# A graph kernel's first layer: sums in two column tiles of 64 features, and index words moved in 96 rows

### Which function is being tuned?

```python
# 6250 nodes, 64 features; 200000 edges (sorted by dst), two attribute rows e0, e1 of 64 each
zmax = jnp.max(z, axis=-1, keepdims=True)
q = GAMMA * zmax[src] * e1 + e0
sum_q = segment_sum(q, dst)
sum_ac = segment_sum(e1, dst)
z_new = BETA * z + (1 - BETA) * sum_q / (sum_ac + 1e-6)
x = layernorm(x + where(deg > 0, z_new, z))
# second layer: attention of 4 heads over the same edges, by dst, then
x = layernorm(x + attention(x) @ Wout)
```

### What does the change do?

The sums use two column tiles of 64 features instead of four of 32, with 24 and 48 moving columns. The loads of the index words take 96 rows in one transfer and each of the two other rows in a transfer of 16 pieces. The stores of the codes and of the turned destinations take 96 rows, and the two rows left in 8 pieces each. The counts waited for follow.

```diff
+            TM = TP_ // 16 * 16
+
+            def load_words(t, flat, done):
+                sp.dma_start(t[0:TM, :], flat[0:TM * RE].rearrange("(a b) -> a b", b=RE)).then_inc(done, 16)
+                for r in range(TM, TP_):
+                    n = RE if r < TP_ - 1 else LR
+                    sp.dma_start(t[r:r + 1, 0:n].rearrange("a (k e) -> a k e", k=16),
+                                 flat[r * RE:r * RE + n].rearrange("(a k e) -> a k e", a=1, k=16)).then_inc(done, 16)
+
             sp.wait_ge(s_init, 1)
-            sp.dma_start(src_raw[0:TP_ - 1, :], src[0:(TP_ - 1) * RE].rearrange("(a b) -> a b", b=RE)).then_inc(s_sall, 16)
-            sp.dma_start(src_raw[TP_ - 1:TP_, 0:LR], src[(TP_ - 1) * RE:E].rearrange("(a b) -> a b", b=LR)).then_inc(s_sall, 16)
-            sp.dma_start(dst_raw[0:TP_ - 1, :], dst[0:(TP_ - 1) * RE].rearrange("(a b) -> a b", b=RE)).then_inc(s_dall, 16)
-            sp.dma_start(dst_raw[TP_ - 1:TP_, 0:LR], dst[(TP_ - 1) * RE:E].rearrange("(a b) -> a b", b=LR)).then_inc(s_dall, 16)
+            load_words(src_raw, src, s_sall)
+            load_words(dst_raw, dst, s_dall)
...
             def put_codes(r, t, n):
                 sp.wait_ge(s_codes, n)
-                sp.dma_start(codes_dram[r, 0:EPAD].rearrange("(p e) -> p e", e=RE), t[:, :]).then_inc(s_coded, 16)
-                sp.dma_start(codes_dram[r, EPAD:EPAD + 4 * SC].rearrange("(p e) -> p e", e=RE), t[0:2, :]).then_inc(s_coded, 16)
+                sp.dma_start(codes_dram[r, 0:TM * RE].rearrange("(p e) -> p e", e=RE), t[0:TM, :]).then_inc(s_coded, 16)
+                for at, rows_ in ((TM * RE, t[TM:TP_, :]), (EPAD, t[0:2, :])):
+                    sp.dma_start(codes_dram[r, at:at + 2 * RE].rearrange("(p k e) -> p k e", p=2, k=8), rows_.rearrange("p (k e) -> p k e", k=8)).then_inc(s_coded, 16)
...
             sp.wait_ge(s_dstt, 1)
-            sp.dma_start(dst_turned.rearrange("(p e) -> p e", e=RE), dst_perm).then_inc(s_dsts, 16)
-            sp.wait_ge(s_dsts, 16)
+            sp.dma_start(dst_turned[0:TM * RE].rearrange("(p e) -> p e", e=RE), dst_perm[0:TM, :]).then_inc(s_dsts, 16)
+            sp.dma_start(dst_turned[TM * RE:EPAD].rearrange("(p k e) -> p k e", p=2, k=8), dst_perm[TM:TP_, :].rearrange("p (k e) -> p k e", k=8)).then_inc(s_dsts, 16)
+            sp.wait_ge(s_dsts, 32)
...
                 for j in range(SJ):
                     h, c = j // CPP, j % CPP
-                    for q in range(4):
-                        n = W if q < 2 else 2 * W
-                        last = pe.matmul(ps[q * QT:(q + 1) * QT, h * 2 * W:h * 2 * W + n], e_sb[slot][:, h, c, q * QT:(q + 1) * QT],
+                    for q in range(2):
+                        n = (q + 1) * W
+                        last = pe.matmul(ps[q * D:(q + 1) * D, h * 2 * W:h * 2 * W + n], e_sb[slot][:, h, c, q * D:(q + 1) * D],
                                          buf[:, j, 0:n], start=(c == 0), stop=(c == CPP - 1))
```

More of the change, by code:

```diff
@@ L59, in gnn_resnorm_kernel @@
     assert NS % UN == 0 and UN % S1 == 0 and UN % (4 * RQ) == 0 and 0 < TAIL <= P and (E - (NS - 1) * SC) % CPP == 0 and NC % CPP == 0
-    assert NS * SC == EPAD and 2 * TP_ == NS and (NCH - H2) % U2 == 0 and NBL > SB and E - FULL * CH > 0 and (E - FULL * CH) % CPP == 0 and 2 * W <= D and NS % 4 == 0
+    assert NS * SC == EPAD and 2 * TP_ == NS and (NCH - H2) % U2 == 0 and NBL > SB and E - FULL * CH > 0 and (E - FULL * CH) % CPP == 0 and 2 * W <= D and TP_ % 16 == 2 and NS % 4 == 0
     UG = -(-NB // 4)
@@ L343, in load_step @@
                     load_rows(g + (0 if i is None else i * (UN // 4)), g % RQ)
-            sp.wait_ge(s_coded, 96)
+            sp.wait_ge(s_coded, 144)
             sp.wait_ge(s_free, 1)
@@ L429, in _ @@
             pool.memset(ones[:, :], 1.0)
-            pool.wait_ge(s_coded, 96)
+            pool.wait_ge(s_coded, 144)
             pool.wait_ge(s_rel, 1)
@@ L555, in lanes_first @@
                 return t.rearrange("r (h j p) -> r h j p", h=2 * h, j=CPP)
-            dve.wait_ge(s_sall, 32)
+            dve.wait_ge(s_sall, 48)
             link(dve.tensor_scalar(lo_a, src_raw, 4, 7, ALU.logical_shift_right, ALU.bitwise_and))
@@ L569, in _ @@
             dve.sem_inc(s_codes, 1)
-            dve.wait_ge(s_dall, 32)
+            dve.wait_ge(s_dall, 48)
             link(dve.tensor_copy(dst_all, dst_raw))
@@ L786, in _ @@
             link(dve.memset(U[:, NW * P:(NW + 1) * P], 0.0))
-            dve.wait_ge(s_dsts, 16)
+            dve.wait_ge(s_dsts, 32)
             for u in range(UG):
@@ L1060, in keep_turned @@
                 act.copy(xt1[u % 2][0:rows_, 0:n], u_turn[u % 2][0:rows_, 0:n]).then_inc(s_xTc, 1)
-            act.wait_ge(s_dsts, 16)
+            act.wait_ge(s_dsts, 32)
             keep_turned(0)
```

### Where does the old version spend its time?

The page is one execution under the profiler, slowest core; times in us unless marked ns, Lnnn a source line. Parts: engine busy times, 40 slices in busy tenths (PEclk is TensorE's granted clock), DMA queues, the critical chain, the costliest instruction groups (busy, mean ns, idle before and its releaser), DMA issues.

```text
span 2891.3 us, 78363 instructions
## 1 busy us (share of the span) xinstructions
PE 2144.7 (74%) x25183; PEld 1557.5 (54%) x25184; DVE 1768.1 (61%) x6022; ACT 1310.4 (45%) x3789; POOL 1896.0 (66%) x2644
## 2 busy tenths in 40 slices
PE   0476776666878787878877878878787877778875
PEld 0365665555746555545545555545565545555554
DVE  2676666676775655555556655655555555656568
ACT  0344333343364444444545544545444444545443
POOL 1355554455677777777777777777777777777750
PEclk9978777787675766676567666776656677776577
DMA  1455555455212122221222212222122221222111
GB/s 43 136 176 178 165 161 164 157 176 165 62 31 43 33 43 44 43 43 36 43 43 43 44 36 43 44 43 43 37 43 43 43 43 36 43 43 43 36 20 24
DMA packets 175709, 197.71 MB, mean 68 GB/s; under 512 B 95155, under 2 KB 97891, under 8 KB 173217
## 3 DMA queue, kind: packets, MB, share of 16 engines
q1 hardware_dynamic: 125030, 138.90, 16.8%
q0 software_dynamic: 50048, 51.35, 9.6%
HBM read 184.87 MB, written 5.25 MB: 66 GB/s over the span
## 4 chain that ended last, share of the span: by engine, by line
POOL 33%; PE 25%; issue 21%; DVE 9%; DMA 6%; SPq 3%; DVEq 1%; ACT 1%; ACTq 0%; POOLq 0%
POOL XS L518 32%; DMA XS<-x_dram,dst_bs 6%; PE psN L1234 3%; PE psS L1397 3%; PE psV L1356 3%; PE psM L1356 3%; PE psX L1225 2%; PE psM L1234 2%; PE psV L1225 2%; PE psT L1351 2%; DVE zm L685 1%; POOL XS L441 1%; DVE O L806 1%; PE psX L1346 1%; PE psN L1346 1%
## 5 line engine op out<-in xcount | busy, mean ns | idle before, releaser
L518 POOL DMA_INDIRECT XS<-x_dram,dst_bs x1564 | 1492.1, 954 | 487.9 <-issue 445.6
L803 DVE SCALAR_TENSOR_TENSOR l_st<-l_st,alpha,rsum 64x1 f32 x782 | 169.5, 217 | 552.7 <-PE psV L1356 279.7
L1397 PE MATMUL psS<-XT,Ubuf 96*128 96x512 f32 x522 | 417.1, 894 | 18.7 <-ACT Ubuf L1084 18.4
L875 DVE TENSOR_REDUCE rmax<-psS 128x1 f32<-128x512 f32 x391 | 270.2, 691 | 39.6 <-issue 16.2
L1356 PEld LDWEIGHTS psV<-XS,PT 128*128 128x128 f32 x1568 | 285.0, 271 | 1.4 <-ACT PT L1133 1.2
L1356 PE MATMUL psV<-XS,PT 128*128 128x64 f32 x1568 | 284.6, 346 | 0.7 <-ACT PT L1133 0.7
L1356 PEld LDWEIGHTS psM<-XS,dst_bs 128*128 128x128 f32 x1560 | 281.5, 270 | 1.6 <-ACT dst_bs L1133 1.6
L1356 PE MATMUL psM<-XS,dst_bs 128*128 128x64 f32 x1560 | 281.6, 345 | 0.7 <-ACT dst_bs L1133 0.7
L1133 ACT COPY PT<-psT 128x512 f32<-128x512 f32 x196 | 114.7, 585 | 349.6 <-PE psT L1351 349.0
L441 POOL TENSOR_TENSOR XS<-XS,zm 128x192 f32<-128x192 f32 x196 | 115.9, 592 | 239.1 <-DVE zm L685 237.7
L1133 ACT COPY dst_bs<-psT 128x512 f32<-128x512 f32 x195 | 114.1, 585 | 343.8 <-PE psT L1351 340.1
(11 more groups left out here) (276 smaller groups left out, 4408.6 us busy)
## 6 DMA issues: line engine op xcount, KB each, us to landing
big<-in_edge_attr_2x SPq DMA_DIRECT2D x195, 512.0 KB, 4.0
big<-dst_turned SPq DMA_DIRECT2D x49, 512.0 KB
XS<-x_dram,dst_bs POOLq DMA_INDIRECT x1564, 2.5
O<-codes_dram SPq DMA_DIRECT2D x200, 6.0 KB
x_dram<-x SPq DMA_DIRECT2D x12, 128.0 KB, 1.9
out<-big SPq DMA_DIRECT2D x12, 128.0 KB
codes_dram<-O SPq DMA_DIRECT2D x3, 392.0 KB
dst_turned<-big SPq DMA_DIRECT2D x1, 784.0 KB
```

What stands on the lines that cost most here:

```text
L518: pool.indirect_dma_start(xs(k, j), None, x1_dram, bass.IndirectOffsetOnAxis(ap=idx2[b % SB][:, k * CPP + j:k * CPP + j + 1], axis=0)).the ...
L803: dve.scalar_tensor_tensor(out=ls, in0=ls, scalar=al[half], in1=rs[half], op0=ALU.mult, op1=ALU.add)
L875: dve.tensor_reduce(rmax[:, q:q + 1], psSc[q][:, :], AX_X, ALU.max)
L1397: pe.matmul(psSc[1 - a][:, :], Ubuf[1 - a][:, :], XT[(J - 1) % 3][:, :], start=True, stop=True).then_inc(s_done, 1)
```

### How long did it take before?

| | before |
|---|---|
| time, median of 3 | 2893.26 us (2886.39 to 2896.32) |
| profiled execution, its own time | 2893.56 us |
| span of that execution | 2891.3 us |
| start-up, to the first load of code rows | 0 to 107.70 us |
| first layer's loop, last sums by TensorE | to 749.82 us |
| 300 to 400 us: PE, PEld, DVE, ACT, POOL busy | 70.68, 58.65, 66.79, 38.08, 52.12 us |
| 300 to 400 us, L1234 (the sums) alone: PE, PEld busy | 38.14, 31.58 us |
| 300 to 400 us, PEld's idle time put down to issue, by tile | 7.5 + 7.3 + 7.1 + 6.8 = 28.7 us |
| whole span: POOL DMA_INDIRECT L518 (second layer) | 1492.1 us busy, 32% of the chain |

### What did the forecast say?

The prediction took the start-up's waits for loads, and TensorE's issue and sums in the loop, with VectorE's floor near 2.5 us a step, as bounds: 2893 - 45 (start-up) - 40 (loop) = 2808 us, range 2755 to 2850.

### What happened to the run time?

Faster: a run takes 5.0% less time than it did.

| | before | after |
|---|---|---|
| time, median of 4 | 2891.49 us (2886.39 to 2896.32) | 2746.77 us (2743.78 to 2750.29) |
| ratio | | 0.950, 95% interval 0.9479 to 0.9522 |
| span of the profiled execution | 2891.3 us | 2743.1 us |
| first reduction of zm by VectorE starts at | 114.70 us | 65.99 us |
| from there to the start of the last (the loop) | 631.9 us | 528.0 us |

The span fell by 148.2 us: 48.7 in the start-up and 103.9 in the loop, less 4.3 in all that follows.

What follows compares the result with a forecast made beforehand.

Steps and rivals of the forecast that it cites:

- Start-up: Before the loop: index words on all DMA engines let the work of 70.4 us begin at about 25; 45 us gained.
- Loop: The loop of the sums, 196 steps of 3.27 us: 0.2 us a step off the chain, 40 us.
- some of its gaps: TensorE in the loop: with matmul and weight records halved, the instruction supply loses some gaps; no separate size given.
- nearly all: TensorE in mid-loop: busy 70.7%, with nearly all of the rest put down to issue.
- The sums lose a sixth of their 1.24 us: Sums in the loop (L1234): they lose only about a sixth of 1.24 us, 0.1 to 0.2 us a step.
- the strongest way to a slower kernel: Loop's sums: two 64-column tiles overlap less than four of 32; 0.3 us more a step, 2907 us; slower given 0.03.
- Floor near 2.5 us by VectorE: Loop: VectorE has 67% of the loop and gives a floor near 2.5 us a step.

### Why was the prediction wrong?

It said 2808 us, in a range of 2755 to 2850, and the kernel took 2746.77 us. Direction and places were right. One of the two terms, the loop's, was mis-sized by more than half. "The loop" below is the first layer's, from VectorE's first reduction of zm to the start of its last: 631.9 us before, 528.0 after.

**Start-up: 45 us said, 48.7 us measured; size right, path only in part.** The step was that index words in 97 rows travel on one DMA engine of sixteen and in 96 rows on all, so that the work VectorE began at 70.38 us begins near 25. It began at 27.43 us, the share of the DMA engines went from 0.06 to 0.90 and more, and with the transfers changed alone the kernel took 2843.0 us, 45.0 less than its own comparison. But VectorE's work at 70.38 us was not what the loop had waited for. The chain of waits of the kernel before runs through the weights, which were queued behind x and landed at 79.03 us, and then through TensorE and ScalarE. The weights came 53.6 us earlier, VectorE's work 43.0 us earlier and is now the end of the chain, and the loop starts 48.7 us earlier, between the two. That 45 came so near is in part luck. The one engine and the sixteen are seen in the rates, 26 GB/s against 226. The Trainium skill, in "DMA: Bandwidth & Descriptors", section "Why a DMA increments its semaphore by 16 and not by 1", gives the rule: as many engines as the largest number up to 16 that divides the outermost size of both sides. By that rule 97 rows get one engine and 96 get sixteen; the trace agrees.

**Loop: 0.2 us a step and 40 us said, 0.53 us a step and 103.9 us measured; the step that failed.** It failed in how the 3.27 us of a step were divided. The prediction knew that the change takes 128 of TensorE's 180 records a step down to 64, and still took only "some of its gaps" off. It should have priced the gaps as a cost of the instruction count. It also misread them: "nearly all" of TensorE's idle time is not issue. The 28.7 us that its table gives are idle time of the weight loads. Of the 29.3 us from 300 to 400 us in which no matmul ran, 21.6 are put down to issue, 5.1 of them one stand at a turn of the loop. The other 16.5 us, at 30.7 superchunks, are 0.54 us a step.

The main cause of the loop's gain is that TensorE no longer runs out of instructions. They arrive in packets of 16 KB, 256 instructions, and while TensorE stood waiting one came about every 4 us. At some 184 a superchunk and VectorE's pace of 2.53 us, TensorE would use up a packet in 3.5 us, so it ran dry: 99 times in the loop it stopped inside a group of matmuls, for 107.9 us in sum, each time until about 1.4 us after the next packet landed. At 120 a superchunk a packet lasts 5.4 us, and 5 such gaps are left, 5.1 us in sum. The loop's 150 packets at 4.01 us are 602 us, near the 631.9 it took; the 101 packets of the kernel after would need 405, well under its 528.0 (estimates from the rate at which packets landed while TensorE stood).

- With the tiles changed alone the loop took 527.6 us, as it did with both; with the transfers alone it took 623.3.
- With the old tiles and every second matmul of the sums left out, so with the instruction count of the changed kernel, 6 gaps were left and the loop took 522.9 us.
- With only an eighth of the attributes' bytes loaded and TensorE's program as it was, the gaps shrank to 76.9 us and the loop to 577.9 us. So the DMA traffic makes the gaps longer, but most of their time is there without it.

TensorE's account of the 103.9 us: 102.8 us less in gaps inside groups, 30.1 us less busy time, 43.8 us more in waits for GpSimd's block, and some 15 us less in other stops.

**"The sums lose a sixth of their 1.24 us": missed.** In mid-loop they took 1.21 us a superchunk in place of 1.24, at a granted clock of 0.93 in place of 0.76. At the 2.4 GHz level a group of the sums takes 1.14 us where it took 0.89: one matmul record takes 0.22 us where it took 0.20, and some 6 of them overlap where it was 14. This is what the prediction held to be the strongest way to a slower kernel, the two wide tiles not overlapping as the four did, at 0.3 us a step, and 0.25 us of it came true. It hardly showed in the loop's time, since the sums are only 6.0% of the chain of waits after the change: TensorE now waits 90.5 us for GpSimd's block where it waited 46.7.

**Floor near 2.5 us by VectorE: right in size.** Steps settle at 2.53 us. The prediction's own figure, 67% of 3.27 us, gives only 2.19 us, which is what VectorE is busy; its pause of 0.54 us every second step makes up most of the rest. The prediction took the step from 3.27 to 3.07 us and didn't say what would keep it that far above this floor.

**What stays open.** How much of the 103.9 us is the clock's. Over the loop the granted clock rose from 0.79 to 0.94, and of 195 groups of `lanes` 18 instead of 65 ran at the times of the 1.2 GHz level. TensorE's busy time fell by 30.1 us although a group of the sums had grown by 0.25 us, 49 us over the loop; so the clock took about 79 us off TensorE's work (an estimate from these two numbers). What raised it is not shown. After a loop turn in which TensorE stands for 3.92 us its groups run at the longer times (1.18 and 1.95 us) and the granted clock is 0.50 from 288.3 to 298.9 us, which looks as if idle time cost clock. But the kernel with half of the sums, in the old tiles, had 6 gaps and a granted clock of 0.60 over its loop. It kept VectorE's pace even so, and it had half the work in the sums. Nor did a run bring the instructions back without array work: additions to an unread register left the number of instruction packets at 101, and one-column matmuls to one tile slowed TensorE itself so far (5.3 us a superchunk, 3270.56 us in all) that no supply could bind. That the count of instructions alone, at unchanged arithmetic, decides is therefore argued from the breaks' 252 instructions, their lag behind the packets, the packets' 4.01 us and the runs above, not shown by one run.

### What carries over to other kernels?

Look for breaks inside a group of TensorE's instructions that wait for nothing: where about 256 instructions lie between two breaks, as here, the engine outruns its instruction packets. Then fewer and larger matmuls can pay even if the array takes longer over them, as long as another engine sets the next floor. Price the gaps by the instructions that the change takes out, down to that floor, and read them from the matmuls' idle time, not from that of the weight loads. And choose the outermost size of a transfer so that 16 divides it: 97 rows moved at 26 GB/s, and 96 rows with a remainder in 16 pieces at 226.

### What was not expected of the hardware?

- The instruction supply did not get fast when the DMA engines were nearly idle (share 0.11): where TensorE stood behind two packets in a row, they landed 3.96 us apart instead of 4.01, though one takes 1.0 to 1.1 us to move. The next packet starts only 1.4 to 1.5 us after TensorE has gone on, so its way is hidden only in part behind the work of the packet before it.
- A matmul of one column cost nearly what one of 24 to 48 columns cost: 16 records of one column, all to one column tile, took 1.01 us, and 16 of 24 and 48 columns, in two tiles of 64, took 1.09.
- A granted clock of 1.00 in a view need not be the 2.4 GHz level. In the kernel with the one-column matmuls each group of 24 matmuls of `lanes` took 1.18 us, the time that the kernel after shows at a granted clock of 0.50, while the view gave 1.00: the trace has no record of the clock before 1192.8 us. The kernel after has none before 77.0 us, and its first group of `lanes`, at 63.62 us, took 1.18 us too.
- At each turn of the loop a step takes about 7 us instead of 2.53, five times in all, before and after the change alike; in the kernel after TensorE stands for 3.92 us at one of them.
